# Head of the layers: first keys' power ahead of the additions and their scaling on ACT by heads, fillers in the first norm, last table switches left out

## The chip, the cores and the metric

One Trainium2 chip, all 8 cores. Each core computes one of eight sequences of 512 tokens, with no exchange between cores. The metric is the device time of the slowest core in microseconds. An execution of a kernel is repeated within a few tenths of a per cent.

## What is computed

Input `x` is (8, 512, 128), float32. Four blocks follow each other, each added to the stream: an RWKV block (token mixing with a decayed scan, then channel mixing), a feed-forward block whose hidden matrix is a butterfly, a causal attention with 16 heads of 64, and six layers of local attention with feed-forward. The change is about the first and the last. Cut to what matters:

```python
x = x + rwkv(layernorm(x))      # ... x = x + rwkv_out @ Wo; xn = ln(x)   <- "first norm" below
#   xk = xn * mix_k + shift(xn) * (1 - mix_k);  xr likewise
#   x = x + (sigmoid(xr @ cm_Wr) + silu(xk @ cm_Wk) @ cm_Wv)
x = x + butterfly_ffn(layernorm(x))
x = x + causal_attention(layernorm(x))
for i in range(6):              # on layernorm(x), its own stream
    q, k, v = split(shift(x) @ Wqkv[i])            # 16 heads of 64
    q = q / max(norm(q), 1e-12) * q_scale ; k = k / max(norm(k), 1e-12) * k_scale
    q = q * cos * s + rotate_half(q) * sin * s ; k likewise with 1/s
    x = x + softmax(window(q @ k.T) * 8) @ v @ Wo[i]       # windows of 32
    a, gate = split(layernorm(shift(x)) @ W1[i] + b1)
    x = x + (a * gelu(gate)) @ W2[i] + b2
```

## The kernel before

The kernel is written engine by engine: PE (matmuls and transposes), DVE, ACT, POOL and SP (DMA) each have their list of instructions, in an order written out by hand, and wait for each other through semaphores. An engine works its list strictly in order, so that a waiting instruction holds all behind it.

`rwkv_ffn` is one serial chain for the whole sequence of 512 tokens, features on the partitions. In its middle stands the norm ahead of the channel mixing: `lnf.turn_in` puts `xb` into token order, DVE takes the statistics, POOL the power -1/2, DVE normalises, `lnf.turn_back` (line 160) turns back on PE. ACT (`spread`, lines 553 and 558) and DVE (`blend`, line 673) make the two mixed streams; PE then makes the gate product (line 504, 128x512), four chunks of the hidden product (`up`, line 456, in two banks, so that the third waits for the first Silu), turns a weight (`turn_up`, line 425) and makes the down product (line 513). ACT takes a tanh of the gate product (line 623), switches the function table (line 583: one activation of a dummy column, which brings the table load) and takes four Silus (line 627). DVE forms `xd` (line 781). `keep_busy` (line 167) puts matmuls of a bf16 identity on PE whose result is never read; before the change it stands in the norm of the feed-forward block (14 and 4) and in the causal stage.

`layers` is a software pipeline over 24 steps `m` (6 layers of 4 tiles of 128 tokens). In round `n`, from -3 on, PE, DVE, ACT and POOL work on steps `n-1` to `n+3` at once. For one step, `w` being Q or K and `j` a half of the 16 heads' columns:
- PE projects (`project`, line 1304) into one of two banks; ACT squares it (`square`, line 1485); DVE multiplies it by the cosine and the sine tables (`weigh`, line 1624). A bank is free for the next projection when `weigh` has read it: the projections of K and Q of all steps go through these two banks in turn.
- DVE sums the squares by head and floors them (`norm_sums`, lines 1607 and 1611); POOL takes the power -1/2 (`reciprocal_norms`, line 1787), adds the cosine and sine parts (`rotate`, line 1796, two halves) and multiplies by the power (`scale_to_one`, line 1807, two halves).
- PE turns keys and queries (`turn_k`, `turn_q`, line 1309), ACT copies them out (lines 1505 and 1494), PE makes the scores (lines 1350 and 1355), DVE the maxima and differences, ACT Exp, PE turns and mixes, and so on, up to the feed-forward part: PE turns (line 1419), DVE statistics (line 1687), POOL the power -1/2 (line 1817, `reciprocal_deviation`), PE up products (line 1436), ACT Gelu (`gelu`, line 1566), DVE gate times value (line 1706), PE down (line 1446).

POOL's order in a round is: `scale_to_one` of the queries of step n+1, a table, `rotate` of the keys of n+2, `reciprocal_deviation` of n, both `reciprocal_norms` of n+2, `scale_to_one` of its keys, `rotate` of its queries. ACT's `gelu` switches the table to Gelu and back to Exp in each step (`switch_to`, line 1522). Step 0 is the head: there is nothing else to do beside it.

## Time and profile before

| | us |
|---|---|
| two runs without the profiler | 710.79 and 711.46, median 711.12 |
| the profiled execution | 696.82 |
| its span on the slowest core (core 5) | 695.0 |
| spans of the eight cores | 683.6 to 695.0 |
| first block and feed-forward | 0 to 102 |
| causal attention | 102 to 216 |
| head of the layers, to the first feed-forward turn | 216 to 262 |
| the pipeline over the steps | 262 to 664 |
| the last step | 664 to 695 |

Times in the rows are microseconds from the span's start on the core that a row's heading names. POOL's and ACT's loads are not a share of the end as such: an engine without a gap for some microseconds bounds that stretch alone.

### The profile page before, as it was taken

How to read it: one execution, taken by the hardware profiler on the slowest of the kernel's cores; microseconds unless marked ns; L12 is line 12 of the kernel's file. 1: busy time of each engine (PE TensorE's matmuls, PEld its weight loads, DVE VectorE, ACT ScalarE, POOL GpSimd, SP SyncE). 2: the span in 40 equal slices, each digit the busy share in tenths (PEclk: the TensorE clock that was granted, in tenths of full speed). 3: DMA queues.
4: the chain of work that ended last, by engine and by line, in shares of the span. 5: the costliest groups of instructions: out<-in, count | busy, mean ns of one | idle time of the engine just before them, and what ended most of it. 6: DMA issues, size and time to landing. Idle time of an engine off the chain costs nothing.

```text
span 695.0 us, 22151 instructions; the slowest of 8 cores (683.6 to 695.0 us)
## 1 busy us (share of the span) xinstructions
PE 603.2 (87%) x8960; PEld 397.9 (57%) x8960; DVE 536.1 (77%) x1183; ACT 401.6 (58%) x823; POOL 404.2 (58%) x324
## 2 busy tenths in 40 slices
PE   1877789999986699999699999999899999999775
PEld 0433434555552266766476766776677677667554
DVE  4799333877775778988778998998699899989652
ACT  2322624565652357766566776776677677767652
POOL 2122003000001999899858898799589988888700
PEclk9996699999999999999999999999999999999995
DMA  8920002000000022222622236222522262222220
GB/s 203 320 103 1 0 3 87 1 2 1 0 1 0 24 66 63 63 56 50 203 65 63 64 82 196 63 63 69 179 64 63 52 212 63 59 53 64 62 67 8
DMA packets 24726, 49.71 MB, mean 72 GB/s; under 512 B 4976, under 2 KB 9072, under 8 KB 23728
## 3 DMA queue, kind: packets, MB, share of 16 engines
q1 hardware_dynamic: 24048, 47.44, 24.4%
q8 instruction: 71, 1.16, 0.7%
q10 hardware_dynamic: 576, 0.85, 0.6%
q14 instruction: 31, 0.25, 0.1%
HBM read 22.98 MB, written 0.26 MB: 33 GB/s over the span
## 4 chain that ended last, share of the span: by engine, by line
PE 28%; ACT 14%; issue 12%; DVE 10%; POOL 4%; DVEq 0%; POOLq 0%; ACTq 0%
ACT L1522 6%; PE lay_ring L1409 5%; PE lay_qk L1304 5%; PE lay_ring L1339 4%; DVE lay_n L1607 2%; PE lay_ffn_x L1446 2%; PE lay_ring L1367 2%; ACT lay_gate L1566 2%; PE lay_ring L1355 2%; ACT lay_pT L1536 2%; DVE lay_probs L1638 2%; PE lay_ring L1309 2%; PE lay_ffn_gate L1436 2%; PE lay_ffn_x L1436 2%; DVE lay_top L1636 2%
## 5 line engine op out<-in xcount | busy, mean ns | idle before, releaser
L1787 POOL TENSOR_TENSOR lay_rn<-lay_n2c,all_minus_half 128x16 f32<-128x16 f32 x48 | 138.5, 2904 | 0.0
L1796 POOL TENSOR_TENSOR lay_qka<-lay_qkc,lay_qks 128x512 f32<-128x512 f32 x96 | 120.2, 1273 | 6.2 <-DVE lay_qks L1624 6.2
L1304 PE MATMUL lay_qk<-all_w_qkv,all_x 128*128 128x512 f32 x192 | 104.8, 630 | 5.8 <-DVE lay_qks L1624 4.4
L1807 POOL TENSOR_TENSOR lay_qkr<-lay_qka,lay_rn 128x512 f32<-128x512 f32 x96 | 98.6, 1049 | 0.0
L1624 DVE TENSOR_TENSOR lay_qkc<-lay_qk,tab_cos 128x512 f32<-128x512 f32 x96 | 65.0, 677 | 27.0 <-ACT lay_sq L1485 23.2
L1624 DVE TENSOR_TENSOR lay_qks<-lay_qk,tab_sin 128x512 f32<-128x512 f32 x96 | 65.3, 680 | 0.0
L1522 ACT ACT_TABLE_LOAD x48 | 61.6, 1283 | 0.8
L144 POOL TENSOR_TENSOR lay_ln_rstd<-lay_ln_vareps,all_minus_half 128x1 f32<-128x1 f32 x4 | 2.2, 553 | 102.1 <-DVE lay_ln_vareps L140 102.0
L1485 ACT ACTIVATE lay_sq<-lay_qk 128x512 f32<-128x512 f32 x96 | 54.6, 600 | 9.5 <-PE lay_qk L1304 9.5
L1817 POOL TENSOR_TENSOR lay_f_rstd<-lay_f_vareps,all_minus_half 128x1 f32<-128x1 f32 x24 | 13.3, 556 | 78.6 <-DVE lay_f_vareps L1687 78.6
L1607 DVE TENSOR_REDUCE lay_n<-lay_sq 128x16 f32<-128x1024 f32 x48 | 58.2, 1212 | 0.7
L1309 PE MATMUL lay_ring<-all_ident,lay_qkr 128*128 128x128 f32 x384 | 54.9, 276 | 2.6 <-POOL lay_qkr L1807 1.5
L1505 ACT COPY lay_kT<-lay_ring 128x512 f32<-128x512 f32 x48 | 27.8, 579 | 49.9 <-PE lay_ring L1309 49.8
L1339 PE MATMUL lay_ring<-all_w_qkv,all_x 128*128 128x512 f32 x96 | 52.3, 627 | 4.4 <-ACT lay_kT L1505 4.2
L1309 PEld LDWEIGHTS lay_ring<-all_ident,lay_qkr 128*128 128x128 f32 x384 | 43.3, 141 | 19.6 <-issue 14.4
L1409 PE MATMUL lay_ring<-lay_aT,all_w_o 128*128 128x128 f32 x384 | 48.2, 280 | 0.0
L1409 PEld LDWEIGHTS lay_ring<-lay_aT,all_w_o 128*128 128x128 f32 x384 | 46.4, 197 | 0.5 <-issue 0.5
L1663 DVE TENSOR_TENSOR lay_att<-lay_ring,lay_rtotal 128x256 f32<-128x256 f32 (+1 forms) x72 | 32.5, 507 | 17.9 <-PE lay_ring L1384 17.9
L1554 ACT ACTIVATE lay_xn<-lay_ffn_x,tab_vecs 128x128 f32<-128x128 f32 x24 | 11.0, 458 | 56.4 <-PE lay_ffn_x L1425 56.4
L1528 ACT ACTIVATE lay_probs<-lay_probs 128x512 f32<-128x512 f32 x48 | 30.2, 630 | 22.5 <-DVE lay_probs L1638 22.5
L1355 PE MATMUL lay_ring<-lay_kT,lay_qT 64*32 64x64 f32 x3072 | 37.5, 225 | 5.6 <-issue 5.6
L1355 PEld LDWEIGHTS lay_ring<-lay_kT,lay_qT 64*32 64x32 f32 x3072 | 32.4, 105 | 17.1 <-issue 16.9
(231 smaller groups left out, 1306.6 us busy)
## 6 DMA issues: line engine op xcount, KB each, us to landing
lay_val<-lay_v_tok SPq DMA_DIRECT2D x144, 128.0 KB, 2.4
all_w_qkv<-w_qkv SPq DMA_DIRECT2D x6, 1536.0 KB, 9.3
lay_val<-lay_v_tok SPq DMA_DIRECT2D x94, 64.0 KB, 2.1
all_w_o<-w_o SPq DMA_DIRECT2D x6, 512.0 KB, 11.5
all_w_heads<-w_heads SPq DMA_DIRECT2D x1, 2048.0 KB, 11.6
all_w<-w SPq DMA_DIRECT2D x6, 341.0 KB, 10.4
all_w<-w SPq DMA_DIRECT2D x6, 192.0 KB, 12.2
rwkv_w_kvr<-w_kvr SPq DMA_DIRECT2D x1, 768.0 KB, 12.2
```

Source lines behind the costliest of these rows:

```text
L1304: pe.matmul(qk_ps[j][:], x0[:, at:at + P], w_qkv[:, l % 2, c0:c0 + BANK], start=True, stop=True).then_inc(proj[w], 1)
L1309: tp = pe.transpose(ring[2 * w + j][:, q % 4 * P:q % 4 * P + P], qkr[:, w, q * P:(q + 1) * P], shared.ident[:])
L1339: pe.matmul(ring[2 + h][:], x0[:, at:at + P], w_qkv[:, l % 2, c0:c0 + BANK], start=True, stop=True).then_inc(v_proj, 1)
L1355: mm = pe.matmul(ring[h][WIN * g:WIN * g + WIN, q * 64:q * 64 + 64], tokens(qT, h)[:, q, WIN * g:WIN * g + WIN], tokens(kT, h)[:, q, k0 + ...
L1409: mm = pe.matmul(ring[0][:, 0:P], w_o[:, l % 2, q, :], aT[:, q, :], start=(q == 0), stop=(q == PAIRS - 1))
L1485: eng.activation(heads(sq[:, w, :])[:, :, j * HALF:(j + 1) * HALF], qk_ps[j][:].rearrange("p (h d) -> p h d", d=HALF), ACT.Square).then_in ...
L1522: eng.activation(warm[:, 1:2], warm[:, 0:1], function).then_inc(warmed, 1)
L1607: dve.tensor_reduce(n2[:, w, :, 0], heads(sq[:, w, :]), AX.X, ALU.add).then_inc(norms[w], 1)
L1624: dve.tensor_tensor(cut(out[:, w, :], k), source, table[:, l % 2, w, i:i + 1, k * HALF:(k + 1) * HALF].to_broadcast([P, HEADS, HALF]), ALU ...
L1787: pool.tensor_tensor(rn[:, w, :], n2c[:, w, :], shared.minus_half[:, 0:HEADS], ALU.pow).then_inc(rnorm[w], 1)
L1796: pool.tensor_tensor(half(qka[:, w, :], j), half(qkc[:, w, :], j), half(qks[:, w, :], j), ALU.add).then_inc(rotated[w], 1)
L1807: pool.tensor_tensor(heads(qkr[:, w, :])[:, :, j * HALF:(j + 1) * HALF], cut(qka[:, w, :], j), rn[:, w, :].unsqueeze(2).to_broadcast([P, H ...
```

## The change

It has three parts. In `rwkv_ffn` twelve fillers on PE follow the norm's turn back. In `layers` the first keys (step 0) are treated in another order: their norm sum stands on DVE ahead of the product of their second half, their power on POOL ahead of their additions, and their scaling is left out on POOL and done on ACT, one activation for each of the 16 heads with the head's factor as scale, ahead of the square of the second key half of step 1. In `gelu` the switch to Gelu in the last step and the switches back to Exp in the last two are left out (in the last step but one Gelu's table stays).

```diff
@@ rwkv_ffn, tensor
             fly_up()
             fly_down()
             lnf.turn_back(pe, 0)
+            keep_busy(pe, shared, y_ps, 12)
 
             pe.wait_ge(cm_in, 16 * 3)
             pe.wait_ge(blended_c, 2)
@@ layers, scalar
+            def scale_first_keys():
+
+                eng.wait_ge(rnorm[K], 1)
+                eng.wait_ge(rotated[K], 2)
+                source = qka[:, K, :].rearrange("p (j h d) -> p h j d", j=2, d=HALF)
+                out = qkr[:, K, :].rearrange("p (h j d) -> p h j d", j=2, d=HALF)
+                for h in range(HEADS):
+                    op = eng.activation(out[:, h, :, :], source[:, h, :, :], ACT.Copy, scale=rn[:, K, h:h + 1])
+                    if h >= HEADS - 2:
+                        op.then_inc(scaled[K], 1)
+
             def gelu(m):
                 if not exists(m):
                     return
                 l = layer_of(m)
-                switch_to(ACT.Gelu, 2 * m)
+                if m < STEPS - 1:
+                    switch_to(ACT.Gelu, 2 * m)
...
-                switch_to(ACT.Exp, 2 * m + 1)
+                if exists(m + 2):
+                    switch_to(ACT.Exp, 2 * m + 1)
...
                 exp(n, 0)
                 square(n + 2, K, 0)
                 exp(n, 1)
+                if n + 2 == 1:
+                    scale_first_keys()
                 square(n + 2, K, 1)
@@ layers, vector
                 gated_product(n - 1)
-                norm_sums(n + 2, K)
+                if n + 2 > 0:
+                    norm_sums(n + 2, K)
...
                 weigh(n + 3, K, 0)
+                if n + 3 == 0:
+                    norm_sums(0, K)
                 sums(n + 1)
                 weigh(n + 3, K, 1)
@@ layers, gpsimd
             def scale_to_one(m, w):
-                if not exists(m):
+                if not exists(m) or (m, w) == (0, K):
                     return
...
                 scale_to_one(n + 1, Q)
                 tables_ahead(n + 1)
+                if n + 2 == 0:
+                    reciprocal_norms(0, K)
                 rotate(n + 2, K)
                 reciprocal_deviation(n)
-                reciprocal_norms(n + 2, K)
+                if n + 2 > 0:
+                    reciprocal_norms(n + 2, K)
                 reciprocal_norms(n + 2, Q)
```

POOL at the head of the layers, before (`lay_qka` is the sum of the cosine and sine parts, `lay_rn` the power, `lay_qkr` the scaled keys or queries):

```order
L144 TENSOR_TENSOR lay_ln_rstd<-lay_ln_vareps,all_minus_half 128x1 x4
L1796 TENSOR_TENSOR lay_qka<-lay_qkc,lay_qks 128x512 x2
L1787 TENSOR_TENSOR lay_rn<-lay_n2c,all_minus_half 128x16 x2
L1807 TENSOR_TENSOR lay_qkr<-lay_qka,lay_rn 128x16x32 x2
L1796 TENSOR_TENSOR lay_qka<-lay_qkc,lay_qks 128x512 x2
L1807 TENSOR_TENSOR lay_qkr<-lay_qka,lay_rn 128x16x32 x2
L193 TENSOR_TENSOR tab_cos<-tab_trig,tab_gains 128x256 x2
```

and after, from the same place:

```order
L144 TENSOR_TENSOR lay_ln_rstd<-lay_ln_vareps,all_minus_half 128x1 x4
L1806 TENSOR_TENSOR lay_rn<-lay_n2c,all_minus_half 128x16
L1815 TENSOR_TENSOR lay_qka<-lay_qkc,lay_qks 128x512 x2
L1806 TENSOR_TENSOR lay_rn<-lay_n2c,all_minus_half 128x16
L1815 TENSOR_TENSOR lay_qka<-lay_qkc,lay_qks 128x512 x2
L1826 TENSOR_TENSOR lay_qkr<-lay_qka,lay_rn 128x16x32 x2
L193 TENSOR_TENSOR tab_cos<-tab_trig,tab_gains 128x256 x2
```

The keys' power has moved from behind the keys' additions to ahead of them, and the pair of scalings of the keys is gone; the queries' power, additions and scaling keep their order.

ACT at the same place, before (`lay_sq` is a square, `lay_kT`, `lay_v_tok` and `lay_qT` are copies out of PSUM):

```order
L1574 COPY all_x<-lay_ring 64x128 x8
L1485 ACTIVATE lay_sq<-lay_qk 128x16x32 x6
L1505 COPY lay_kT<-lay_ring 128x4x128
L1485 ACTIVATE lay_sq<-lay_qk 128x16x32 x2
L1516 COPY lay_v_tok<-lay_ring 128x512
```

and after:

```order
L1588 COPY all_x<-lay_ring 64x128 x8
L1486 ACTIVATE lay_sq<-lay_qk 128x16x32 x5
L1565 ACTIVATE lay_qkr<-lay_qka,lay_rn 128x64 x16
L1486 ACTIVATE lay_sq<-lay_qk 128x16x32
L1506 COPY lay_kT<-lay_ring 128x4x128
L1486 ACTIVATE lay_sq<-lay_qk 128x16x32 x2
L1517 COPY lay_v_tok<-lay_ring 128x512
```

The 16 scalings stand between the fifth and the sixth square, that is ahead of the square of step 1's second key half.

## Rows read from the trace of the kernel before

**Rows 1.** The page: granted TensorE clock in 40 slices of the span, in tenths
```profile
PEclk9996699999999999999999999999999999999995
```

**Rows 2.** Time line, core 5, norm and channel mixing: start, us, engine, line, out<-in
```profile
70.03 2.05 PE L416 MATMUL rwkv_k<-rwkv_dn_x,rwkv_grow_m 128*128 128x128 f32 x8 [1.05 <-DVE rwkv_dn_x L649]
...
71.86 1.06 PE L160 MATMUL rwkv_up<-all_ident,rwkvf_ln_hat 128*128 128x128 f32 x4
...
76.09 2.05 PE L504 MATMUL rwkv_tok<-rwkv_mixed_c,rwkv_c_r 128*128 128x512 f32 x2 [3.17 <-DVE rwkv_mixed_c L673]
...
78.17 0.60 ACT L623 ACTIVATE rwkv_sig<-rwkv_tok 128x512 f32<-128x512 f32 x1 [1.89 <-PE rwkv_tok L504]
...
80.19 0.58 ACT L627 ACTIVATE rwkv_out_c<-rwkv_up 128x512 f32<-128x512 f32 x1
...
83.43 3.60 PE L513 MATMUL rwkv_y<-rwkv_out_c,rwkv_c_v 128*128 128x512 f32 x8
...
87.14 0.69 DVE L781 SCALAR_TENSOR_TENSOR rwkv_xd<-rwkv_xc,rwkv_y 128x512 f32<-128x512 f32 x1 [7.64 <-PE rwkv_y L513]
...
88.38 3.19 PE L167 MATMUL rwkv_k<-all_identb 128*128 128x512 bf16 x14
```

**Rows 3.** Windows, core 5: us, busy of PE, PEld, DVE, ACT, POOL, clock
```profile
76.09:81.00 4.91, 4.91 (x6) 2.00 (x7) 2.06 (x7) 2.76 (x5) 0.00 (x0) 0.50 0.00 0
```

**Rows 4.** Core 7, last step: a row of the time line, then a window
```profile
666.88 1.97 PE L1396 MATMUL lay_ring<-all_ident,lay_att 128*128 128x128 f32 x8 [1.27 <-DVE lay_att L1663]
...
669.90:671.50 1.60, 1.60 (x17) 1.60 (x16) 1.28 (x4) 0.00 (x0) 0.00 (x0) 1.00 0.02 5
```

**Rows 5.** Time line, core 5, POOL at the head of the layers
```profile
226.25 2.49 POOL L1796 TENSOR_TENSOR lay_qka<-lay_qkc,lay_qks 128x512 f32<-128x512 f32 x2 [6.19 <-DVE lay_qks L1624]
228.69 5.80 POOL L1787 TENSOR_TENSOR lay_rn<-lay_n2c,all_minus_half 128x16 f32<-128x16 f32 x2
...
238.92 2.06 POOL L1807 TENSOR_TENSOR lay_qkr<-lay_qka,lay_rn 128x512 f32<-128x512 f32 x2
```

**Rows 6.** The same, DVE: product of the second key half, norm sum
```profile
224.88 0.69 DVE L1624 TENSOR_TENSOR lay_qkc<-lay_qk,tab_cos 128x512 f32<-128x512 f32 x1 [0.31 <-ACT lay_sq L1485]
...
226.09 1.21 DVE L1607 TENSOR_REDUCE lay_n<-lay_sq 128x16 f32<-128x1024 f32 x1
```

**Rows 7.** The same, PE: step 1's last query projection, turns of keys and queries
```profile
235.49 1.12 PE L1304 MATMUL lay_qk<-all_w_qkv,all_x 128*128 128x512 f32 x2 [0.58 <-DVE lay_qks L1624]
236.57 0.66 PE L1309 MATMUL lay_ring<-all_ident,lay_qkr 128*128 128x128 f32 x4
...
241.03 1.09 PE L1309 MATMUL lay_ring<-all_ident,lay_qkr 128*128 128x128 f32 x8 [1.52 <-POOL lay_qkr L1807]
```

**Rows 8.** Time line, core 5, ACT with a scale per partition in the first block
```profile
57.03 1.27 ACT L548 ACTIVATE rwkv_dn_same<-rwkv_dn_x,rwkv_fly_w 128x128 f32<-128x128 f32 x4
...
73.78 1.33 ACT L558 ACTIVATE rwkv_late_c<-rwkv_xn_c,rwkv_rest 128x512 f32<-128x512 f32 x2
```

**Rows 9.** Windows, core 5, head of the layers, columns as in rows 3
```profile
227.40:231.10 3.70, 1.10 (x2) 0.30 (x2) 3.67 (x7) 1.18 (x2) 3.70 (x3) 1.00 0.02 4
231.20:234.60 3.40, 3.29 (x4) 1.13 (x4) 1.70 (x4) 0.60 (x1) 3.40 (x3) 0.50 0.00 0
```

**Rows 10.** Time line, core 5, norm ahead of the first feed-forward part
```profile
259.67 0.15 DVE L1687 TENSOR_SCALAR lay_f_vareps<-lay_f_moments 128x1 f32<-128x1 f32 x1
...
260.84 0.55 POOL L1817 TENSOR_TENSOR lay_f_rstd<-lay_f_vareps,all_minus_half 128x1 f32<-128x1 f32 x1
```

**Rows 11.** Time line, ACT in the last step: two rows of core 6, one of core 5
```profile
686.09 1.28 ACT L1522 ACT_TABLE_LOAD   x1
...
687.49 0.85 ACT L1566 ACTIVATE lay_gate<-lay_ffn_gate,tab_vecs 128x128 f32<-128x128 f32 x3
...
687.79 0.87 ACT L1566 ACTIVATE lay_gate<-lay_ffn_gate,tab_vecs 128x128 f32<-128x128 f32 x3 [0.23 <-PE lay_ffn_gate L1436]
```

**Rows 12.** Time line, core 5, PE in step 4
```profile
347.43 1.12 PE L1396 MATMUL lay_ring<-all_ident,lay_att 128*128 128x128 f32 x4 [5.19 <-issue]
```

## The prediction

> **What bounds the kernel now.** I read the page first, its line of granted clocks above all: the fourth and fifth slices (52 to 87 us) and the last stand at 6, 6 and 5 where nearly all others stand at 9 [rows 1]. That middle, some 400 us of a software pipeline over 24 tiles, the change leaves alone, unless a stall shifts in it (last rival). What it touches are three pieces at the edges, so I read the time lines of those pieces on core 5, the slowest, in order of time: the norm after the token mixing (70 to 88 us), the head of the layers (220 to 262 us) and the last tile (685 to 692 us). The reader is to look in each for the engine that works without a gap while the others wait. The profiled execution took 696.82 us, the two unprofiled runs 711.12 us in the median, 14.3 us more. I work out differences on the profiled execution and add them to 711.12; a difference of 0.1% is the same on either. What a measurement of this kernel tells from no change I take as 2%, 14 us.
>
> **Fillers in the first norm.** The transposes back (L160) end at 72.92. PE then idles 3.17 us for the blend, and begins the gate product (L504) at 76.09 at the low clock, 0.50 until 81.00 [rows 2, 3]. The fillers (L167, 128x512 bf16) stand in that idle time. Fourteen of them took 3.19 us at the high clock, 0.22 us each [rows 2]; at the low level, half the clock, I estimate 0.43. Twelve are 2.6 us all fast and 5.2 us all slow, against 3.17 us of cover. So all hangs on when the clock rises. The burst without fillers worked 4.91 us before it did [rows 3]. With fillers PE works without a break from 70.03 on: 2.05 us of products (L416), the transposes that run into them, the fillers [rows 2]. Counted 4.9 us from there the rise is at about 74.9. Fillers: 2.0 us slow are 4.6 of them, 7.4 fast are 1.6 us, end 76.5. On core 7 work began at 666.88 and the clock stands at 1.00 from 669.90, at most 3.0 us later [rows 4], which would put the rise at 73.1 and the fillers' end at 75.5. I take a gate product that starts 0.2 us late.
>
> What a high clock from there is worth: at the low clock the product takes 2.05 us and its reader, the tanh (L623), starts 2.08 after it [rows 2]; at the high one a product of the same shape takes 1.12 [rows 7], so its reader starts after 1.15. That is 0.93. From the tanh to the first Silu (L627) it is 2.02 us on ACT, the table load within it, either way [rows 2]. The third chunk of the hidden product waits for the first Silu (0.61 with its hand-over); the third and the fourth take 0.86 each (the down product's four take 3.60 less a tail), four transposes 0.44. The down product (L513) then starts 1.15 + 2.02 + 0.61 + 1.72 + 0.44 = 5.94 us after the gate product; before it was 83.43 - 76.09 = 7.34 [rows 2]. Gain 1.4, less 0.2: **1.2 us**. It is on the path: the sum `xd` (L781) waits for PE [rows 2]. Bounds: 1.9 us gained on a core whose old slow stretch was longer than here; 1.3 lost if no rise comes before the fillers end at 78.1, 2.0 us late, and only part of the 1.4 comes back.
>
> The row of core 7 bears on one more thing: of those 3.0 us 1.97 were transposes against the identity, as L160 is, and the clock was up 1.0 us behind them [rows 4]. The Trainium skill, "TensorE: Matmul & The Clock Gate", Part 4: PE-mode transpose, says that transposes do not count as work for the clock. By that page the rise would come about a transpose block later or more, the gate product would be up to 2 us late and this part worth nothing; by the row, 1.2 us. The measurement decides, but the rule is kept as a rival.
>
> **The head of the layers.** POOL works here without a gap: two additions (L1796) from 226.25, two powers (L1787) to 234.5, the scaling of the keys and so on, the scaling (L1807) of the queries from 238.92 [rows 5]. The change makes four moves.
> - The norm sum of the first keys (1.21, and some 0.2 for the floor behind it) goes ahead of the second half's products, which started at 224.88 [rows 6]. The power of the keys can start at 224.88 + 1.21 + 0.2 + 0.1 for the hand-over = 226.4 instead of after the additions, and lasts 2.9 (5.80 for two). The additions end at 229.3 + 2.5 = 231.8. The price is that the second half's products, and with them the second query projection, come 1.4 us later; that is hidden, since DVE and PE wait for POOL further on.
> - POOL loses the scaling of the first keys. Its stream is then 226.4 + 2.9 + 2.5 + 2.9 (power of the queries) + 2.5 + 2.05 = 239.25 at the end of the queries' scaling, where it was 240.98 [rows 5]: **1.7 us earlier**.
> - ACT gets 16 scalings of 128x64. No row has that shape. With a scale per partition, four of 128x128 took 1.27 us and two of 128x512 took 1.33; with a tail of 0.1 behind the last (estimated) that is 0.29 and 0.62 from one to the next [rows 8]. A line through both gives 0.19 + 0.84 ns an element, 0.24 at 64 columns; the ends are 0.19 (nothing for the columns) and 0.29 (no cheaper than 128). I take 0.24, on the line between the two rows, 3.9 us in all, 231.85 to 235.8; PE got POOL's keys at 236.5.
> - But behind them on ACT now stands the square of tile 1's second key half (0.6 us), which had been done early. It is now done at 236.4. For it wait DVE's two products (1.3 us as from 224.88 on [rows 6]) and for these PE's last query projection of tile 1, which stands in PE's order ahead of the turn of the first keys. That projection goes from 235.49 to 237.8, and the turn from 236.57 to 238.9 [rows 7]: **2.3 us later**, although the keys were ready sooner.
>
> What becomes of the 2.3: the turn of the queries (L1309, eight) began at 241.03 after 1.52 us of waiting for POOL, so PE was free for it at 239.51, 2.94 us after the keys' turn began [rows 7]. Now POOL is ready at 239.3 and PE at 241.8, so the queries and the first scores come 0.8 us later. PE also idles from 234.6 to 237.8. Before, its clock fell to 0.50 near 231.15, after a stretch in which it had worked 1.10 us of 3.70 [rows 9], harmlessly, as POOL was late anyway. Now such a fall hits projections on the path: up to 0.85 us for each of two, and I count 0.6 us. Scores: +1.4 us. One thing comes back. The power for tile 0's feed-forward norm (L1817) stood ready at 259.82 and began at 260.84, behind POOL's additions [rows 10]; with POOL 1.5 us ahead that 1.0 is gone. **Head: +1.4 - 0.9, 0.5 us slower.** After it the pipeline has its own path through PE and ACT, where neither POOL's lead nor the moved work counts. Bounds: at 0.19 us a scaling and no fall, 1.6 us gained; at 0.29 with the fall, 2.7 us lost.
>
> **Last table switches.** Three table loads with their dummy activations go: the one back to Exp after tile 22, and both of tile 23. On core 5 Gelu (L1566) waited 0.23 us for PE until 687.79 after the switch was over; on core 6, where PE was faster, it began at 687.49 right behind the switch [rows 11]. PE takes some 0.9 us for Gelu's input there, the switch 1.5, so Gelu could start 0.5 us earlier; but the product of gate and value waits for a later matmul, and at most 0.3 us of it shows. The last switch stands behind all work. **0.0 to 0.3 gained, 0.1 taken.** The load's row shows 1.28 us, and Gelu's start on core 6 is 1.40 after the load's [rows 11]. The Trainium skill, "ScalarE: Activation LUTs", What ACT_TABLE_LOAD costs, gives 1.28 for the load, which agrees, and with the drain 2.66 for a switch; by the page leaving one out would be worth 1 us more where ACT is last, and the row contradicts that here.
>
> **Sum.** -1.2 + 0.5 - 0.1 = -0.8, and 696.82 becomes 696.0; on the scale of the runs 711.12 becomes **710.3 us**.
>
> **Rivals.**
> - *ACT holds the head.* The 16 scalings cost 0.29 each, PE falls to the low clock in its wait and the first scores come 3 us late instead of 1.4. Price 2.7 against 0.5, time 711.12 - 1.2 + 2.7 - 0.1 = 712.5, slower than before. It decides from 0.27 us a scaling. For it: small instructions never cost in proportion; against: the line between two sizes.
> - *The fillers overrun.* Transposes do not help the clock, the twelve take 4.7 to 5.2 us for 3.17 of cover. Price 0.2 to 1.3 lost where I take 1.2 gained: 711.12 + 0.7 + 0.5 - 0.1 = 712.2. Against it core 7's row.
> - *The head pays.* Scalings near 0.19 to 0.22 and no fall; POOL's 1.7 us come through: 711.12 - 1.2 - 1.6 - 0.1 = 708.2. For it: POOL is the engine without a gap.
> - *A stall moves.* In tile 4 PE stood 5.19 us with nothing it waits for in the program [rows 12], while the weights of a layer were being loaded; it looks like a load of instructions behind them. Twenty-four more instructions on PE shift where such a load falls, 1 to 2 us either way: 708.8 to 711.8. The change then doesn't show its own effect.
>
> **How the numbers follow.** Forecast 0.45, ACT holds the head 0.17, fillers overrun 0.13, head pays 0.15, moved stall 0.10. The forecast's own range is 709.3 to 711.3. To leave out no more than 0.2 I go down to 707.8 and up to 713.0. None of the cases reaches 14 us: faster 0.02, within 2% 0.96, slower 0.02.
>
> **What would show it.** Right: twelve fillers, the later ones at 0.22; a granted clock of 1.00 in the gate product; `xd` 1.0 to 1.5 us nearer to the transposes. POOL's scaling of the first queries done 1.7 us earlier, counted from the first projection; 16 scalings in 3.9 us; the keys' turn 2.3 later; first scores 0.8 to 1.4 later; tile 0's norm power without a wait. Wrong: a gate product still at 0.50, fillers that end 1 us after the blend, scalings off 0.24 by 0.03, or first scores no later than before.

## The result, and the profile after

The changed kernel is slower than before: the ratio of its runs to those of before is 1.0046, 95% interval 1.0024 to 1.0069. On the 711.12 us of before that is 714.4 us (712.8 to 716.0), where I had said 710.3 and a range of 707.8 to 713.0. It is within the 2% that I called "same", but the sign is wrong and the time lies outside the range. Some executions run with the clock of one die's cores reduced, whatever the kernel: ratios and mean core spans below leave them out, and of the profiled execution of the changed kernel I read cores 2 to 7 for that reason, of others those that I call undisturbed.

The trace can be cut at marks that lie on every core's path. In the table the first turn-in of the layers is the row of L131 at 216.24 on core 5 before and 215.06 after; the first scores are the products with `tab_mask`; the first turn back is that of `lay_f_hat` in step 0.

| stretch, us | before, 8 cores | after, cores 2 to 7 | predicted change |
|---|---|---|---|
| first norm: turn back (L160) to turn-in of the causal stage | 30.5 to 31.2 | 29.3 to 29.5 | -1.2 |
| causal stage | 113.7 to 114.2 | 113.7 to 114.2 | 0 |
| turn-in of the layers to first scores | 26.7 to 27.0 | 30.1 to 30.9, core 2: 27.35 | +1.4 |
| first scores to first turn back | 18.8 to 19.0 | 19.2 to 19.6 | -0.9 |
| 23 steps, mean over the cores | 419.5 | 421.4 | 0 |

**The norm came as worked out.** The fillers are the row of L167. Time line of the changed kernel, core 5 (start, us, engine, line, out<-in), beside [rows 2]:

```profile
71.88 1.06 PE L160 MATMUL rwkv_up<-all_ident,rwkvf_ln_hat 128*128 128x128 f32 x4
...
72.74 3.72 PE L167 MATMUL rwkv_y<-all_identb 128*128 128x512 bf16 x12
...
76.29 1.02 PE L505 MATMUL rwkv_tok<-rwkv_mixed_c,rwkv_c_r 128*128 128x512 f32 x2
...
82.26 3.60 PE L514 MATMUL rwkv_y<-rwkv_out_c,rwkv_c_v 128*128 128x512 f32 x8
```

and windows of the same core (us, busy of PE, PEld, DVE, ACT, POOL, then the clock), beside [rows 3]:

```profile
72.70:74.90 2.20, 2.20 (x8) 0.85 (x6) 0.67 (x3) 1.89 (x3) 0.00 (x0) 0.55 0.00 0
74.90:76.30 1.40, 1.40 (x9) 0.68 (x7) 1.06 (x2) 1.40 (x5) 0.00 (x0) 1.00 0.00 0
76.30:77.30 1.00, 1.00 (x4) 0.52 (x3) 0.96 (x4) 0.01 (x1) 0.00 (x0) 1.00 0.00 0
```

The clock rises about 74.7 (the 0.55 of the first window is 0.50 with its last tenth at 1.00; 74.9 was worked out), the gate product starts 0.20 us later than in [rows 2] and takes 1.02 instead of 2.05, and the down product follows 5.97 us behind it (5.94 worked out). The turn-in of the causal stage comes 1.19 us nearer.

**The head did not.** POOL and ACT do what was worked out (core 5, beside [rows 5]):

```profile
225.45 2.91 POOL L1806 TENSOR_TENSOR lay_rn<-lay_n2c,all_minus_half 128x16 f32<-128x16 f32 x1 [6.58 <-DVE lay_n2c L1627]
228.33 2.49 POOL L1815 TENSOR_TENSOR lay_qka<-lay_qkc,lay_qks 128x512 f32<-128x512 f32 x2
...
230.91 3.92 ACT L1565 ACTIVATE lay_qkr<-lay_qka,lay_rn 128x64 f32<-128x64 f32 x16 [1.27 <-POOL lay_qka L1815]
...
236.10 2.06 POOL L1826 TENSOR_TENSOR lay_qkr<-lay_qka,lay_rn 128x512 f32<-128x512 f32 x2
```

Sixteen scalings in 3.92 us, 0.245 each (0.24 taken), the queries' scaling done 23.1 us after the turn-in against 24.7: 1.6 earlier (1.7). But PE needs from its last query projection to the first scores 9.19 us on core 5 and 5.61 on core 2. Core 5, beside [rows 7]:

```profile
236.79 2.08 PE L1305 MATMUL lay_qk<-all_w_qkv,all_x 128*128 128x512 f32 x2 [2.42 <-DVE lay_qks L1640]
238.66 1.06 PE L1310 MATMUL lay_ring<-all_ident,lay_qkr 128*128 128x128 f32 x4
240.45 2.08 PE L1340 MATMUL lay_ring<-all_w_qkv,all_x 128*128 128x512 f32 x2 [0.73 <-ACT lay_kT L1506]
242.32 2.77 PE L1310 MATMUL lay_ring<-all_ident,lay_qkr 128*128 128x128 f32 x12
244.88 1.26 PE L1340 MATMUL lay_ring<-all_w_qkv,all_x 128*128 128x512 f32 x2
245.98 0.59 PE L1351 MATMUL lay_ring<-tab_mask,all_identb 128*128 128x512 bf16 x2
```

and core 2 of the same execution:

```profile
235.52 1.13 PE L1305 MATMUL lay_qk<-all_w_qkv,all_x 128*128 128x512 f32 x2 [2.19 <-DVE lay_qks L1640]
236.48 0.60 PE L1310 MATMUL lay_ring<-all_ident,lay_qkr 128*128 128x128 f32 x4
237.81 1.12 PE L1340 MATMUL lay_ring<-all_w_qkv,all_x 128*128 128x512 f32 x2 [0.73 <-ACT lay_kT L1506]
238.78 1.47 PE L1310 MATMUL lay_ring<-all_ident,lay_qkr 128*128 128x128 f32 x12
...
241.13 0.59 PE L1351 MATMUL lay_ring<-tab_mask,all_identb 128*128 128x512 bf16 x2
```

Row by row it is the same list of instructions, on core 5 at about half the speed. The windows say why (their last number but two is the granted clock); first core 5, then core 2:

```profile
236.80:245.30 8.50, 7.77 (x21) 5.01 (x22) 5.06 (x8) 3.51 (x7) 8.50 (x8) 0.50 0.06 15
```

```profile
233.50:241.10 7.60, 4.85 (x22) 2.77 (x23) 5.28 (x9) 4.18 (x9) 7.60 (x9) 0.99 0.03 8
```

The last query projection starts 21.7 us after the turn-in on both cores, and the 3.58 us between 9.19 and 5.61 are all of the 3.57 by which the cores' first scores differ. Of the six cores read, five stand on the slow side. I had seen this fall (it is the second line of [rows 9]) and priced it at two projections; on core 5 it lasts until the queries are turned. On cores 3, 6 and 7 the clock comes back and falls a second time, behind PE's wait for the last query projection. Core 7:

```profile
230.90:234.10 3.20, 3.20 (x4) 0.96 (x4) 0.99 (x2) 3.20 (x15) 3.20 (x2) 0.50 0.00 0
234.30:237.50 3.20, 1.19 (x4) 0.53 (x4) 2.40 (x3) 0.67 (x2) 3.20 (x4) 1.00 0.00 0
237.70:244.30 6.60, 5.87 (x19) 3.77 (x18) 3.85 (x7) 3.92 (x7) 6.60 (x6) 0.50 0.15 34
```

In the middle one PE works 1.19 of 3.20 us; in the last one it makes the value projection and the turns, on the path and at the low clock.

**The relief was half, and a stop of PE took it back.** The power for the first feed-forward norm no longer waits (262.75 to 262.99, beside [rows 10]), but DVE has two products of its own (L1640, the second is shown) ahead of the normalisation, and PE stops among the scores. DVE and POOL, then PE, core 5:

```profile
262.75 0.15 DVE L1703 TENSOR_SCALAR lay_f_vareps<-lay_f_moments 128x1 f32<-128x1 f32 x1
262.99 0.56 POOL L1836 TENSOR_TENSOR lay_f_rstd<-lay_f_vareps,all_minus_half 128x1 f32<-128x1 f32 x1 [4.95 <-DVE lay_f_vareps L1703]
263.47 0.68 DVE L1640 TENSOR_TENSOR lay_qks<-lay_qk,tab_sin 128x512 f32<-128x512 f32 x1
264.07 0.40 DVE L1711 TENSOR_SCALAR lay_f_hat<-lay_ffn_x,lay_f_moments,lay_f_rstd 128x128 f32<-128x128 f32 x1
```

```profile
262.79 1.47 PE L1356 MATMUL lay_ring<-lay_kT,lay_qT 64*32 64x64 f32 x126
265.19 0.27 PE L1356 MATMUL lay_ring<-lay_kT,lay_qT 64*32 64x64 f32 x2 [0.93 <-issue]
```

PE stands 0.93 us two products before the end, with nothing in the program to wait for. No core of before has this gap.

**The last step.** Gelu (L1579) starts 1.48 us after the affine (L1555) where it was 1.88 in [rows 11] (685.61 for the affine there), and now waits for PE; core 6:

```profile
686.01 0.46 ACT L1555 ACTIVATE lay_xn<-lay_ffn_x,tab_vecs 128x128 f32<-128x128 f32 x1 [5.70 <-PE lay_ffn_x L1426]
687.49 0.87 ACT L1579 ACTIVATE lay_gate<-lay_ffn_gate,tab_vecs 128x128 f32<-128x128 f32 x3 [1.02 <-PE lay_ffn_gate L1437]
```

From the last turn back to the down product it is 3.53 on core 2 and 3.61 on core 4, where it was 3.64 and 3.71: 0.1, as taken. On the other cores this stretch moves by -0.6 to +0.9 us; the shortest of all is 3.64 before and 3.43 after, so the saving is 0.1 to 0.2.

### The profile page after: what moved, and what is told of

It reads as the page before. It is cut to its first block, busy times and chain, and to the rows that moved or that the text cites. A ratio compares the mean times of both kernels' runs of the same rounds, so it can differ in the third digit from the quotient of the medians.

```text
span 710.6 us, 22183 instructions; the slowest of 8 cores (690.2 to 710.6 us)
## 1 busy us (share of the span) xinstructions
PE 624.9 (88%) x8972; PEld 406.0 (57%) x8972; DVE 536.9 (76%) x1183; ACT 401.1 (56%) x833; POOL 402.2 (57%) x322
## 4 chain that ended last, share of the span: by engine, by line
PE 32%; ACT 13%; DVE 11%; issue 10%; POOL 1%; DVEq 0%; POOLq 0%; ACTq 0%
PE lay_qk L1305 6%; PE lay_ring L1410 6%; ACT L1523 5%; PE lay_ring L1340 5%; DVE lay_n L1623 3%; PE lay_ring L1310 3%; PE lay_ring L1368 2%; PE lay_ffn_x L1447 2%; PE lay_ring L1356 2%; DVE lay_probs L1654 2%; DVE lay_top L1652 2%; ACT lay_gate L1579 2%; ACT lay_pT L1537 1%; PE lay_ffn_gate L1437 1%; PE lay_ffn_x L1437 1%
## 5 line engine op out<-in xcount | busy, mean ns | idle before, releaser
L1826 POOL TENSOR_TENSOR lay_qkr<-lay_qka,lay_rn 128x512 f32<-128x512 f32 x94 | 96.6, 1049 | 0.0
L1640 DVE TENSOR_TENSOR lay_qkc<-lay_qk,tab_cos 128x512 f32<-128x512 f32 x96 | 65.0, 677 | 23.9 <-ACT lay_sq L1486 23.6
L1640 DVE TENSOR_TENSOR lay_qks<-lay_qk,tab_sin 128x512 f32<-128x512 f32 x96 | 65.3, 681 | 0.0
L1506 ACT COPY lay_kT<-lay_ring 128x512 f32<-128x512 f32 x48 | 27.8, 579 | 54.2 <-PE lay_ring L1310 54.1
L1310 PEld LDWEIGHTS lay_ring<-all_ident,lay_qkr 128*128 128x128 f32 x384 | 44.8, 145 | 18.6 <-issue 17.5
L1088 DVE TENSOR_REDUCE cau_top<-cau_scores 128x1 f32<-128x128 f32 (+2 forms) x64 | 28.3, 485 | 25.6 <-PE cau_scores L937 25.6
L1410 PEld LDWEIGHTS lay_ring<-lay_aT,all_w_o 128*128 128x128 f32 x384 | 44.9, 192 | 0.5 <-issue 0.5
L1356 PEld LDWEIGHTS lay_ring<-lay_kT,lay_qT 64*32 64x32 f32 x3072 | 32.5, 105 | 19.3 <-issue 19.3
L1555 ACT ACTIVATE lay_xn<-lay_ffn_x,tab_vecs 128x128 f32<-128x128 f32 x24 | 11.0, 458 | 56.6 <-PE lay_ffn_x L1426 56.6
## 6 DMA issues: line engine op xcount, KB each, us to landing
all_w_heads<-w_heads SPq DMA_DIRECT2D x1, 2048.0 KB, 12.7
```

What stands on the lines that cost most here:

```text
L1310: tp = pe.transpose(ring[2 * w + j][:, q % 4 * P:q % 4 * P + P], qkr[:, w, q * P:(q + 1) * P], shared.ident[:])
L1356: mm = pe.matmul(ring[h][WIN * g:WIN * g + WIN, q * 64:q * 64 + 64], tokens(qT, h)[:, q, WIN * g:WIN * g + WIN], tokens(kT, h)[:, q, k0 + ...
L1410: mm = pe.matmul(ring[0][:, 0:P], w_o[:, l % 2, q, :], aT[:, q, :], start=(q == 0), stop=(q == PAIRS - 1))
L1640: dve.tensor_tensor(cut(out[:, w, :], k), source, table[:, l % 2, w, i:i + 1, k * HALF:(k + 1) * HALF].to_broadcast([P, HEADS, HALF]), ALU ...
L1826: pool.tensor_tensor(heads(qkr[:, w, :])[:, :, j * HALF:(j + 1) * HALF], cut(qka[:, w, :], j), rn[:, w, :].unsqueeze(2).to_broadcast([P, H ...
```

## The experiments

Three explanations are tried. The *clock theory*: what the head lost is work at the low clock on the path. The *order theory*: it is the wait of the square, of the last query projection and of the keys' turn behind the sixteen scalings. The *count theory*: PE stops at places that go by the number of its instructions, and fillers move these places.

Times are for the stretches of the table above; "norm" is the first of them, and scores are counted from the turn-in of the layers. "Mean core span" is the mean over the four cores of a die and over all timed executions, with its standard error; it is finer than a ratio of slowest cores. In the first and the third group the runs of before alone went from 704.8 to 746.7 us, so I take no verdict from ratios there; those groups are read by their traces, and what matters was timed again in the fourth and fifth.

### First group: the parts

Fillers alone:

```diff
             lnf.turn_back(pe, 0)
+            keep_busy(pe, shared, y_ps, 12)
```

> The kernel before with the twelve fillers alone. Both theories of the head agree here: the stretch from the transposes back (L160) to the turn-in of the causal stage, 30.5 to 31.2 us on the cores before, should be 29.3 to 29.5 as in the changed kernel, and the head of the layers as before (26.7 to 27.0 us from its first turn-in to its first scores). Time 1.0 to 1.5 us under before. A rival, that the fillers cost something further on by moving where PE has to wait with nothing in the program to wait for, expects a new gap of 0.5 us or more inside the scores of step 1 and no gain in the whole.

Measured: norm 29.3 to 29.9. First scores 27.0 on four cores, 27.2 to 27.9 on the others; the stretch behind them 19.0 to 19.5. The rival's gap is there on all eight cores, 0.66 to 0.97 us (core 3):

```profile
257.62 1.47 PE L1356 MATMUL lay_ring<-lay_kT,lay_qT 64*32 64x64 f32 x126
259.77 0.27 PE L1356 MATMUL lay_ring<-lay_kT,lay_qT 64*32 64x64 f32 x2 [0.69 <-issue]
```

Ratio 0.9923 (0.9853 to 0.9992), but the mean core span was 692.2 against 689.9 of before: the two contradict each other, and the fourth group times it again.

The three moves at the head alone (the diff of the change without its fillers and its two table lines):

> The kernel before with the three moves at the head of the layers alone (norm sum and power of the first keys ahead, their scaling on ACT), no fillers, table switches as before. Theory (the head term was mis-sized): first scores 30 to 31 us after the first turn-in of the layers on most cores, where before has 26.7 to 27.0, and a time 3.5 to 4.5 us over before. Rival (the loss comes from fillers that shift where instruction loads fall): first scores within 0.5 us of my forecast of +1.4, time 0 to 1.5 us over before.

Measured: first scores 28.5 to 30.1, later than my forecast on all cores but on most under the 30 to 31 of the changed kernel, so between the two expectations; the stretch behind them 18.54 to 18.8, not 18.8 to 19.0: here the relief shows, 0.2 to 0.45 us. Ratio 0.9956 (0.9898 to 1.0014).

The same with PE kept busy in its two long waits:

```diff
+                if n == -1:
+                    keep_busy(pe, shared, ffn_gate, 8)
                 project(n + 2, K, 0)
...
+                if n == -1:
+                    keep_busy(pe, shared, ffn_gate, 8)
                 project(n + 2, Q, 1)
```

> The three moves at the head, and beside them 8 fillers on PE in each of its two long waits there (ahead of the first projection of step 1's keys and ahead of the last projection of step 1's queries), into the bank of the gate product, which is not in use yet. Clock theory: of the 4 us that the first scores come late, 3 to 3.5 are work at a clock of 0.50; with the clock held the first scores come 26.9 to 27.7 us after the turn-in on every core, and the time is within 1 us of before. Order theory (the square and the last query projection behind the sixteen scalings cost it all): with the clock held the first scores still come over 29.5 us after the turn-in, time 3 us or more over before.

Measured: 27.35 on cores 4 and 7, 28.6 to 29.2 on the others, so neither theory's number. On core 0 the first eight fillers fell into a stretch at the low clock and took 3.09 us where core 4 has 1.89; all behind them came 1.2 later, at the high clock. From the last query projection to the scores the two cores then need 5.83 and 5.61 us, as core 2 of the changed kernel did. The clock is confirmed, and fillers are shown to do harm when they run slow. Ratio 1.0021 (0.9974 to 1.0068).

The order of DVE and POOL alone, scaling left on POOL:

> The norm sum and the power of the first keys ahead, but the scaling left on POOL. Both theories put the loss behind the scalings on ACT; then this one costs nothing: first scores 26.8 to 27.2 us after the turn-in, time within 0.5 us of before. If instead the order of DVE and POOL alone starves PE (its second query projection comes 1.4 us later), first scores come 1 us or more later than before.

Measured: first scores 26.85 to 27.2. This part costs 0.1 to 0.2. Ratio 0.9839 (0.9782 to 0.9896), which no stretch of its trace explains and which I don't use.

### Second group: count, clock, order

Eight fillers instead of twelve, nothing else:

```diff
             lnf.turn_back(pe, 0)
+            keep_busy(pe, shared, y_ps, 8)
```

> The kernel before with 8 fillers instead of 12 in the first norm, nothing else. With twelve fillers PE stops for 0.66 to 1.1 us two score products before the end of step 1's scores, with nothing in the program to wait for; without them it doesn't. Theory: the place of that stop goes by the count of PE's instructions, of which a filler has two (a weight load and a product); with 8 fillers it falls four products later, behind the scores, where PE waits 0.7 us for the normalised tile anyway, so the stretch from the first scores to the first turn back of the feed-forward part is 19.0 us again and not 19.4. Rival: the stop comes from the clock or the data of that moment; then it stays two products before the end, or goes wherever the clock falls. The fillers' own gain: 1.2 us if the clock is up before they end, less if the gap from the eighth filler to the gate product lets it stay low.

Measured: norm 29.3 on every core, the whole gain with two thirds of the fillers. The stop is gone: 18.8 to 19.1 again. The count theory told it. (The scores came at 27.0 to 27.2, but at 28.6 on core 7, where the granted clock was 0.50 from 236.6 on.)

The changed kernel with fillers in the two waits of the head:

```diff
+                if n == -1:
+                    keep_busy(pe, shared, ffn_gate, 4)
                 project(n + 2, K, 0)
...
+                if n == -1:
+                    keep_busy(pe, shared, ffn_gate, 8)
                 project(n + 2, Q, 1)
```

> The changed kernel with PE kept busy in the two long waits of the head: 4 fillers ahead of the first projection of step 1's keys, 8 ahead of the last projection of its queries. Clock theory: first scores 27.3 us after the turn-in of the layers wherever the clock is up at the queries' turn, and 28.5 at most where the fillers themselves ran at 0.50; the changed kernel has 30.1 to 30.9 on six cores. Order theory: 29.5 or more on most cores although the clock is up.

Measured: 27.35 on four of the six undisturbed cores, 28.3 and 28.7 on the two where the four fillers ran slow (1.91 us on core 5). As the clock theory has it. The stop moved too, and exactly: 12 fillers more, 12 products earlier (core 1).

```profile
259.70 1.36 PE L1356 MATMUL lay_ring<-lay_kT,lay_qT 64*32 64x64 f32 x114
261.85 0.34 PE L1356 MATMUL lay_ring<-lay_kT,lay_qT 64*32 64x64 f32 x14 [0.79 <-issue]
```

In the first group's kernel with 16 fillers in the head and none in the norm it stands behind 122 products, 4 earlier than with 12 (core 4, 1.20 us).

The changed kernel with the first turn of the keys ahead of the held projection:

```diff
-                project(n + 2, Q, 1)
-                turn_k(n + 1, 0)
+                if n == -1:
+                    turn_k(0, 0)
+                    project(1, Q, 1)
+                else:
+                    project(n + 2, Q, 1)
+                    turn_k(n + 1, 0)
```

> The changed kernel with the turn of the first keys' first half moved on PE ahead of the last projection of step 1's queries. The order part of the loss is that this projection, late behind the sixteen scalings and the square, holds the keys' turn by 2.3 us. Without that hold the keys' turn begins 20 us after the turn-in instead of 22.7, and where the clock stays up the first scores come 26.0 to 26.5 us after it, under the 26.7 to 27.0 of before. If the clock still falls in PE's wait they come at 28 to 30. If the rival holds, that the turn was not what the late projection held, the scores come no earlier than in the changed kernel on cores of the same clock (27.35).

Measured: keys' turn at 19.5 to 19.85; first scores 25.9, 25.9 and 26.1 on three cores, 28.3 to 28.5 on five. Both halves of the expectation hold. Windows behind the keys' turn, core 3 and then core 0:

```profile
235.90:240.10 4.20, 4.13 (x18) 2.35 (x18) 4.13 (x8) 2.65 (x5) 4.20 (x6) 1.00 0.06 14
```

```profile
236.80:242.00 5.20, 5.16 (x12) 2.98 (x13) 4.89 (x8) 2.05 (x4) 5.20 (x7) 0.50 0.00 0
```

The changed kernel with the scalings behind the square:

```diff
-                if n + 2 == 1:
-                    scale_first_keys()
                 square(n + 2, K, 1)
+                if n + 2 == 1:
+                    scale_first_keys()
```

> The changed kernel with the sixteen scalings behind the square of step 1's second key half instead of ahead of it. The square is then done 1 us earlier, the last query projection is no longer held by the scalings, but the keys are ready 2.9 us later. Order theory: keys' turn again about 22.7 us after the turn-in, as late as in the changed kernel, now for want of the keys themselves; first scores 27.0 to 27.6 where the clock is up. Clock theory adds: PE's wait ahead of the last query projection is 1 to 2 us shorter and one of that length stands behind it, so the clock still falls on most cores, and there the scores come at 29 or later.

Measured: keys' turn 21.3 to 22.6, scores 26.05 on two cores with the clock up, 28.3 to 30.1 on four. With the clock up the scores come 1.3 us earlier than with the scalings ahead of the square, and 0.6 to 0.9 earlier than before the change. I had not expected that (27.0 to 27.6), and why it is so stays open; the clock falls on most cores, which I had.

### Third group: a version without the losses

The changed kernel again:

> The changed kernel again, beside two others on the same chip. Both theories expect what the parts gave: 1.2 to 1.7 us gained in the first norm, the first scores 30 to 31 us after the turn-in of the layers on most cores and 27.4 on those where the clock is up at the queries' turn, about 1 us lost in the middle; 2 to 4 us over before.

Measured: norm 29.3 to 29.6, scores 30.1 to 31.0 on four undisturbed cores, 27.35 on two. The changed kernel repeats itself.

Eight fillers and the two table lines of the change, head as before:

> The kernel before with 8 fillers in the first norm and the last table switches left out, the head as before. If the head is what loses: first norm 29.3 us, head 27.0, 19.0 and 17.45 as before, last step 0.1 shorter, 1.0 to 1.5 us under before less what the fillers shift in the middle (up to 1 us), and 3 us under the changed kernel. If the loss were the fillers' or the table's, it would stand with the changed kernel.

Measured: norm 29.3; head 27.0 to 27.2 on five of the six undisturbed cores (27.8 on one), then 18.6 to 19.0 and 17.4 to 17.5 us to the next step, as expected. Mean core span 689.7 ± 0.4 beside 690.7 ± 0.5 of before and 694.7 ± 0.3 of the changed kernel.

Keys first, and the clock held with few instructions:

```diff
+def keep_busy_long(pe, shared, bank, count):
+    for _ in range(count):
+        pe.matmul(bank[:], shared.ident[:], shared.ident[:].unsqueeze(1).to_broadcast([P, BANK // P, P]), start=True, stop=True,
+                  skip_group_check=True)
...
             lnf.turn_back(pe, 0)
+            keep_busy_long(pe, shared, y_ps, 2)
...
+                if n == -1:
+                    keep_busy_long(pe, shared, ffn_gate, 1)
+                    keep_busy(pe, shared, ffn_gate, 2)
                 project(n + 2, K, 1)
...
                     turn_k(0, 0)
+                    keep_busy_long(pe, shared, ffn_gate, 1)
                     project(1, Q, 1)
```

> The changed kernel with the turn of the first keys ahead of the last query projection of step 1, and PE kept busy in the head by few instructions: one long filler (128x512 in float32, 1.0 us and four instructions) and two short ones ahead of the projection of step 1's second key half, one long one behind the first keys' turn; in the first norm two long fillers in place of twelve short ones. Clock theory: the clock is up at the queries' turn on nearly all cores and the first scores come 25.9 to 26.5 us after the turn-in everywhere; as 20 instructions are added ahead of them and not 24, the stop falls behind the scores and the stretch to the first turn back is 18.5 to 19.0 us. Then head and norm together are 2 to 2.5 us under before, the whole 1 to 2.5 us under before. If the clock falls all the same, first scores at 28 to 28.5 and no gain over before.

Measured: first scores 25.9 to 26.1 on all eight cores. Before it were 26.7 to 27.0, in the changed kernel 27.35 to 30.9: with the clock held and the keys first the moves do pay. The stretch behind was 18.9 to 19.5 and not 18.5 to 19.0: 20 instructions put the stop right behind the scores, not past them. The whole, expected 1 to 2.5 us under before, was 0.7 under when it was timed again in the fifth group.

### Fourth group: what twelve fillers cost

Twelve products of a single column (24 instructions, hardly any work):

```diff
+def keep_short(pe, shared, bank, count):
+    for _ in range(count):
+        pe.matmul(bank[:, 0:1], shared.identb[:], shared.identb[:, 0:1], start=True, stop=True, skip_group_check=True)
...
             lnf.turn_back(pe, 0)
+            keep_short(pe, shared, y_ps, 12)
```

> The kernel before with twelve products of a single column in the first norm (24 instructions on PE, a tenth of the work of the fillers), nothing else. Count theory: the first norm as before (30.5 to 31.2 us), the stop of PE two products before the end of step 1's scores as with twelve fillers, steps 16 to 17 and 17 to 18 (counted from 0) near 18.8 us instead of 17.7, mean core span 1 to 3 us over before. Rival (the earlier start): no stop in the scores, all as before within 0.5 us.

> Twelve fillers alone, again, beside eight. Count theory: first norm 29.3 us, and 1 to 3 us more mean core span than with eight. If the first comparison was chance, the same as eight within 0.7 us.

> Eight fillers alone. First norm 29.3 us, no stop in the scores of step 1, mean core span 0.5 to 1.3 us under before. If it stands no lower than before, the stops that it moves in the middle (step 2 to 3 took 18.8 us with it instead of 17.8) cost what the norm gives.

| | ratio to before | mean core span, us | norm | step 2 to 3 | step 12 to 13 |
|---|---|---|---|---|---|
| before | 1 | 690.1 ± 0.2 | 30.5 to 31.2 | 17.8 | 18.8 to 21.6 |
| 12 single columns | 1.0035 (1.0010 to 1.0060) | 692.7 ± 0.2 | 30.5 to 30.8 | 18.2 to 19.3 | 18.2 to 19.6 |
| 12 fillers | 1.0025 (0.9996 to 1.0054) | 691.7 ± 0.3 | 29.3 to 29.9 | 18.4 to 19.1 | 18.2 to 19.4 |
| 8 fillers | 0.9978 (0.9945 to 1.0011) | 689.3 ± 0.2 | 29.3 | 17.9 to 19.0 | 17.7 to 18.7 |

A step is counted from one turn back of the feed-forward part to the next, from step 0 on; norm and steps of before are read from the trace of the kernel before. By the ratios, which are of the slowest cores, neither the twelve nor the eight fillers are clear of no effect; by the mean core span the three kernels stand 2.6, 1.6 and -0.8 us from before, each ± 0.3. Instructions without work cost 2.6 us. They stop PE in the same product as twelve fillers do (core 3):

```profile
258.52 1.47 PE L1362 MATMUL lay_ring<-lay_kT,lay_qT 64*32 64x64 f32 x126
261.23 0.27 PE L1362 MATMUL lay_ring<-lay_kT,lay_qT 64*32 64x64 f32 x2 [1.24 <-issue]
```

The interval from step 2 to step 3 is 17.8 us on all eight cores before and 17.9 to 19.3 with any of these additions, that from 15 to 16 goes from 17.7 or 17.8 on all eight to 18.2 to 20.1; others get shorter. From 16 to 17 it is 18.4 to 20.1 with the single columns, as expected; from 17 to 18 it is 17.6 to 18.1, where I had expected 18.8.

The stop in the scores is one of many. Two more of the changed kernel, core 5: the longest, in step 4, and one between steps 16 and 17:

```profile
348.50 0.37 PE L1385 MATMUL lay_ring<-lay_val,lay_pT 64*32 64x64 f32 x2 [5.15 <-issue]
...
568.48 0.65 PE L1385 MATMUL lay_ring<-lay_val,lay_pT 64*32 64x64 f32 x40 [2.08 <-issue]
```

The longest is the stop of [rows 12], 5.19 us before, and stands twelve products earlier in the list than there; with the 12 single columns it is in the same place, 5.14 us. Number PE's products from the program's start, on the cores whose trace has all of them: every stop of 0.6 us or more, in every kernel here, stands at one of the same numbers (to within one), as that of step 4, behind product 2832. The added instructions push the work through these fixed places; which of them show, and how long a stop lasts, differs.

Added up over a core, PE's stops of 0.3 us or more for which the profile names no releaser take 12.7 us before (mean of the eight cores of the profiled execution), 15.6 with the single columns, 14.5 with twelve fillers and 13.0 with eight. That is 2.9, 1.8 and 0.3 more, each from one execution in which cores differ by up to 3 us from their mean; the mean core spans, with the 1.3 us of the norm put back for the fillers, ask for 2.6, 2.9 and 0.5. Why a stop costs more in one place than in another is not shown.

### Fifth group: side by side

> The changed kernel. By the parts: +1.6 (twelve fillers: 1.3 gained in the norm, 2.6 to 2.9 lost behind it by their count) and +2 to +3 (head, clock at 0.50 at the queries' turn on six or so of eight cores), 3.5 to 4.5 us over before in mean core span, ratio 1.004 to 1.007.

> The moves at the head alone. If the clock at the head and the fillers' count add up: mean core span 2 to 3 us over before, and 1 to 2 us under the changed kernel. If the head were harmless without the fillers: within 0.7 us of before.

> The changed kernel with keys first, the clock held in the head and 20 instructions added on PE. First norm 29.3 us, first scores 25.9 to 26.1, the stretch behind them 19.2; mean core span 0.5 to 1.5 us under before and 4 to 5 us under the changed kernel.

> The same with two fillers fewer in the norm of the feed-forward block (12 for 14), so that 16 instructions are added on PE ahead of step 1's scores and not 20. Count theory: no wait over 0.3 us ahead of the first turn back (L1433), the stretch from the first scores to it 18.5 to 18.6 us instead of 19.2, mean core span 0.5 us or more under e5_best. If the count doesn't matter there: 19.2 again.

The last one differs from the one before it by

```diff
-            keep_busy(pe, shared, k_ps, 14)
+            keep_busy(pe, shared, k_ps, 12)
             lnf.turn_back(pe, 1)
```

| | ratio to before | mean core span, us |
|---|---|---|
| before | 1 | 689.6 ± 0.2 |
| changed kernel | 1.0074 (1.0052 to 1.0097) | 694.2 ± 0.3 |
| head alone | 1.0019 (0.9986 to 1.0052) | 692.0 ± 0.3 |
| keys first, clock held, 20 instructions | 0.9971 (0.9944 to 0.9998) | 688.9 ± 0.3 |
| the same, 16 instructions | 0.9975 (0.9951 to 0.9999) | 687.6 ± 0.3 |

The parts add up, within their errors: 1.6 for the twelve fillers (fourth group) and 2.4 for the head are 4.0, and the changed kernel stands 4.6 over before, just over the 3.5 to 4.5 expected. By the ratio of slowest cores the head alone is not clear of no effect. Two fillers fewer in a later norm take the stop away; with 20 instructions (core 3 of the third group's run) and with 16 (core 1):

```profile
256.20 1.48 PE L1363 MATMUL lay_ring<-lay_kT,lay_qT 64*32 64x64 f32 x128
258.61 0.27 PE L1433 MATMUL lay_ffn_x<-all_ident,lay_f_hat 128*128 128x128 f32 x1 [0.93 <-DVE lay_f_hat L1726]
```

```profile
257.70 1.48 PE L1363 MATMUL lay_ring<-lay_kT,lay_qT 64*32 64x64 f32 x128
259.44 0.33 PE L1433 MATMUL lay_ffn_x<-all_ident,lay_f_hat 128*128 128x128 f32 x1 [0.26 <-DVE lay_f_hat L1726]
```

The view names DVE in both, but in the first `lay_f_hat` had long been done; I take it for the same stop. The stretch is 18.5 to 18.8 instead of 19.2 to 19.5, on every core, and the mean core span 1.3 us lower (0.5 or more was expected). This version is some 0.25% under before (the interval barely leaves out 1) and 1% under the changed kernel; its scores come at 25.6 to 26.1, and its clock stands at 1.00 in the part of the head that the changed kernel ran slow (core 1, whose scores come at 240.9):

```profile
230.00:240.00 10.00, 7.27 (x28) 3.47 (x28) 6.76 (x11) 7.35 (x23) 10.00 (x9) 1.00 0.00 0
```

## Why the prediction was wrong

**The filler term, in the norm: right.** Clock up at 74.9, gate product 0.2 late, 1.2 us gained: measured 74.7, 0.2 and 1.2. The Trainium skill, "TensorE: Matmul & The Clock Gate", Part 4: PE-mode transpose, holds that transposes do not count for the clock. PE worked from 70.04, the transposes of L160 in the middle, and the clock was up at 74.7, 4.7 us on, where it took 4.91 us of products in [rows 3], so not a transpose block later; this trace speaks against the rule, though no run tries it by itself.

**The filler term, as a whole: wrong, -1.2 stood where +1.6 was measured** (mean core span). The step that failed, and the larger of two, is that the sum put moved stalls at nothing: I named the mechanism in the rival "A stall moves", gave it 0.10 and "1 to 2 us either way", and kept it out of the sum. It is no matter of chance. Twenty-four instructions ahead move each stop of PE by exactly that many instructions in the list, and these kernels lose 2.6 to 2.9 us by it, more than the norm gives. I had looked at one stop (5.19 us in [rows 12]), where each core of before has six to ten of 0.6 us or more; that they would cost more, and not less, in their new places could not be read from the rows.

**The head term: +0.5 stood where +2.4 was measured alone, and more beside the fillers.** Its parts:
- Scalings 0.24 each, POOL 1.7 earlier, keys' turn 2.3 later: measured 0.245, 1.6, and 2.4 on the core where the clock was up. Order's part in the scores: 0.8 predicted, 0.4 to 0.65 measured where the clock was up (27.35 against 26.7 to 26.95).
- The clock fall: 0.6 predicted, 2.7 to 3.6 measured in the changed kernel, 1.2 to 2.8 with the head alone (28.5 to 30.1 against 27.35). I let it end with the two projections on the path. But it lasted on, or came a second time behind PE's longer wait, and PE at the low clock was on the path in the value projection (2.08 for 1.12), the keys' turn (1.06 for 0.60) and the queries' turns (2.77 for 1.47). This is the step of the head that failed. My rival "ACT holds the head" had the slow clock in it and came near in price, 2.7, but hung it on scalings of 0.29; they cost 0.245, so it did not happen as told.
- The relief of 0.9 for the feed-forward norm: 0.2 to 0.45, as DVE's own two products stand ahead; and with twelve fillers the stop took it back.

**The last table switches: right**, 0.1 to 0.2 us. The Trainium skill, "ScalarE: Activation LUTs", What ACT_TABLE_LOAD costs, puts a switch at 2.66 us, which would have made one switch less worth over 1 us more where ACT is last; the 1.40 of [rows 11] stands against it. Gelu started 0.4 earlier, then bound by PE, and 0.1 of it reached the next product.

So of the miss of 4.1 us against the result on record (3.3 instead of -0.8) the two terms carry most: where the parts were timed, each beside before, 2.8 for the fillers' stops and 1.9 for the head, 4.7 together, of 5.4 there (4.6 by the mean core span instead of -0.8). The other 0.7 is about the error of these sums; the later scores of the head beside the fillers, below, could also carry it.

What stays open: why the head alone gets its scores at 28.5 to 30.1 and with the fillers, on most cores, at 30.1 to 31.2. With the head alone PE's slow stretch mostly lies earlier, and ends before the queries are turned (keys' turn 22.8 to 23.6, scores some 5.2 after it on most cores), with the fillers later (22.7 to 23.6, scores some 7.4 after it). How the clock's fall lines up with the wait was not varied by itself. That PE's stops go by the count of its instructions is shown; that a load of instructions is what stops it is argued from that, not seen.

## What to carry to other kernels

A move that makes PE wait longer is to be priced with PE at half speed until its next long stretch of unbroken work, not for one or two instructions; where cores of one execution differed by some 3 us in the same list of instructions, the granted clock was the place to look first. Fillers are worth their work only where the clock is up or rises with them, and each one is also two instructions: take the fewest that do it (eight did what twelve did, and so did two long ones), and time the kernel as a whole. Before such a change is judged by the piece it aims at, put in the same number of instructions without work as a control.

## What was not expected of the hardware

- Where PE stops with nothing to wait for goes by the count of instructions ahead: with 24 more the stop stands after 126 of the 128 score products, with 32 more after 122, with 48 more after 114, with 20 right behind the last, with 16 it is hidden in a wait. It cost some 0.6 to 1.3 us a time there, others up to 2.7, and that of step 4 from 1.8 to 5.2.
- The stops of 0.6 us or more stand multiples of 126 products apart, to within two (behind products 1320, 2328, 2832, 3335, 4343 and so on of PE's list, in every kernel); 126 products are with their weight loads 252 instructions.
- Twelve products of a single column, added once, cost 2.6 ± 0.3 us of 690; some steps get longer by 1 us or more, others shorter.
- One long filler (128x512, float32) took 1.02 us and four instructions, where four short ones (bf16) took 1.03 and eight.
- Four fillers at the low clock took 1.91 us where they took 1.03 at the high one; behind eight that ran partly slow (3.09 us for 1.89) all came 1.2 us later.
